# Per-tile row sums around the norms of a four-layer graph block

## What was changed

In a stage with a norm the row sums are made for one node tile at a time, each in one bank of the first pair in turn. TensorE's order becomes: sum 0, conditioning 0, sum 1, conditioning 1, sum 2, transposes 0, conditioning 2, sum 3, transposes 1, conditioning 3, sum 4, transposes 2, conditioning 4, transposes 3. The transposes of tile 4 move into the next column product, between its first and its second half of nodes. VectorE takes each tile from add to shift before the next one; the low parts of tiles 0 to 2 move in between: those of tiles 0 and 1 behind the variance of tiles 2 and 3, that of tile 2 behind the scale of tile 4. The bank plan follows that order, with other banks for the four column blocks of `m1` behind it. SP's two waits name the last tile's sum. The last layer's second product keeps its pairs.

```
--- before.py
+++ after.py
@@ -360,11 +360,18 @@
                         (("t", i, n, 2), one(b, 0)), (("c", i, n, 4), both(a)), (("t", i, n, 3), one(b, 1)),
                         (("t", i, n, 4), one(d, 0))]
             layer = i if n == 2 else i - 1
-            sums = [((name, layer, 0), both(a)), (("c", i, n, 0), both(b)), ((name, layer, 1), both(c)),
-                    (("c", i, n, 1), both(d)), (("c", i, n, 2), both(b)), ((name, layer, 2), one(a, 0))]
-            return sums + [(("t", i, n, 0), one(a, 1)), (("t", i, n, 1), one(c, 0)), (("c", i, n, 3), both(d)),
-                           (("t", i, n, 2), one(c, 1)), (("c", i, n, 4), both(b)), (("t", i, n, 3), one(d, 0)),
-                           (("t", i, n, 4), one(a, 0))]
+
+            def total(t):
+                return ((name, layer, t), one(a, t % 2))
+
+            def factors(t):
+                return (("c", i, n, t), both((b, d)[t % 2]))
+
+            def turned_input(t):
+                return (("t", i, n, t), one(c, t % 2))
+
+            return [total(0), factors(0), total(1), factors(1), total(2), turned_input(0), factors(2),
+                    total(3), turned_input(1), factors(3), total(4), turned_input(2), factors(4), turned_input(3), turned_input(4)]
 
         plan = normed(None, 0, 1, 0, 1, 2, 3)
         turn_slots = [0, 2, 1, 3]
@@ -374,11 +381,11 @@
             z = [turn_slots[(len(keys) + n) % 4] for n in range(4)]
             slots = [z[0], z[1], z[2], z[3]]
             plan += normed("o", i, 2, *slots)
-            after = [slots[1], slots[0], slots[2], slots[3]]
+            after = [slots[0], slots[3], slots[1], slots[2]]
             plan += [(("m1", i, f), both(after[f])) for f in range(FT)]
             if i < LAYERS - 1:
                 plan += normed("m2", i + 1, 1, *after)
-                turn_slots = [after[1], after[0], after[2], after[3]]
+                turn_slots = [after[0], after[3], after[1], after[2]]
             else:
                 plan += [(("m2", i, n), both(after[n])) for n in range(3)]
         a0, a1, a2, a3 = after
@@ -516,7 +523,7 @@
                 if i == LAYERS - 1:
                     B.wait_filled(sp, ("av", i, H1 - 1))
                     load(AW, aw3.partition_broadcast(128), "aw")
-                B.wait_filled(sp, ("o", i, 2))
+                B.wait_filled(sp, ("o", i, NT - 1))
                 if i < LAYERS - 1:
                     load_weight("wq", i + 1)
                 else:
@@ -524,7 +531,7 @@
                 B.wait_filled(sp, ("m1", i, FT - 1))
                 if i < LAYERS - 1:
                     load_weight("wk", i + 1)
-                    B.wait_filled(sp, ("m2", i, 2))
+                    B.wait_filled(sp, ("m2", i, NT - 1))
                     load_weight("wv", i + 1)
                 else:
                     sp.wait_ge(sig("x1_stored"), 32)
@@ -1174,12 +1181,11 @@
                 B.release(key, v.scalar_tensor_tensor(XN[:, t, :], XN[:, t, :], rstd[:, t:t + 1], B.view(key)[:, D:2 * D],
                                                       ALU.mult, ALU.add))
 
-            def mid_low(i, n):
+            def mid_low(i, n, t):
                 low = (YL, YL2)[n - 1]
-                for t in range(NT):
-                    key, tile = ("t", i, n, t), slice(TILE * t, TILE * (t + 1))
-                    dve.wait_ge(sig("input_high"), NT * (2 * i + n - 1) + t + 1)
-                    B.release(key, v.tensor_tensor(low[:, :, tile], B.blocks(key, FT, 128), YH[:, :, tile].bitcast(f32), ALU.subtract))
+                key, tile = ("t", i, n, t), slice(TILE * t, TILE * (t + 1))
+                dve.wait_ge(sig("input_high"), NT * (2 * i + n - 1) + t + 1)
+                B.release(key, v.tensor_tensor(low[:, :, tile], B.blocks(key, FT, 128), YH[:, :, tile].bitcast(f32), ALU.subtract))
 
             def mid_add(key, pair):
                 B.wait_filled(dve, key)
@@ -1193,31 +1199,20 @@
 
             def mid_norm(i, n, name, layer):
 
-                mid_add((name, layer, 0), PAIRS[0])
-                mid_pads(n)
-                mid_stats(0)
-                mid_stats(1)
-                mid_var(i, n, 0)
-                mid_scale(i, n, 0)
-                mid_var(i, n, 1)
-                mid_scale(i, n, 1)
-                mid_shift(i, n, 0)
-                mid_shift(i, n, 1)
-                mid_add((name, layer, 1), PAIRS[1])
-                mid_stats(2)
-                mid_stats(3)
-                mid_var(i, n, 2)
-                mid_scale(i, n, 2)
-                mid_var(i, n, 3)
-                mid_add((name, layer, 2), PAIRS[2])
-                mid_stats(4)
-                mid_shift(i, n, 2)
-                mid_var(i, n, 4)
-                mid_scale(i, n, 3)
-                mid_shift(i, n, 3)
-                mid_scale(i, n, 4)
-                mid_shift(i, n, 4)
-                mid_low(i, n)
+                for t in range(NT):
+                    mid_add((name, layer, t), (t,))
+                    if t == 0:
+                        mid_pads(n)
+                    mid_stats(t)
+                    mid_var(i, n, t)
+                    if t in (2, 3):
+                        mid_low(i, n, t - 2)
+                    mid_scale(i, n, t)
+                    if t == NT - 1:
+                        mid_low(i, n, t - 2)
+                    mid_shift(i, n, t)
+                mid_low(i, n, NT - 2)
+                mid_low(i, n, NT - 1)
 
             mid_pads(1)
             mid_stats(0)
@@ -1229,7 +1224,8 @@
                 if t >= 1:
                     mid_shift(0, 1, t - 1)
             mid_shift(0, 1, NT - 1)
-            mid_low(0, 1)
+            for t in range(NT):
+                mid_low(0, 1, t)
 
             def head_weights(k):
 
@@ -1713,12 +1709,14 @@
 
                     split_columns(B, key, WHIGH[SLOT[name]], WLOW[SLOT[name]], key[2], YH, x_low, lambda c: None, lambda c: None)
 
-                def columns3_by_half(key, name, x_low, n):
+                def columns3_by_half(key, name, x_low, n, between=None):
 
                     B.claim(pe, key)
                     part = slice(128 * key[2], 128 * (key[2] + 1))
                     high, low, out_view = WHIGH[SLOT[name]], WLOW[SLOT[name]], B.view(key, 128)
                     for place, lo, tiles in ((0, 0, 3), (512, HALF_W, NT)):
+                        if tiles == NT and between:
+                            between()
                         pe.wait_ge(sig("input_high"), NT * (2 * i + n - 1) + tiles)
                         now, cols_ = slice(place, place + HALF_W), slice(lo, lo + HALF_W)
                         for c in range(FT):
@@ -1731,27 +1729,23 @@
 
                 def rows3_normed(name, weight, high, low, ready, bias, i2, n2):
 
-                    def rows3(n):
-                        split_rows_pair(B, (name, i, n), PAIRS[n], high, low, WHIGH[SLOT[weight]], WLOW[SLOT[weight]],
+                    def rows3(n, tiles):
+                        split_rows_pair(B, (name, i, n), tiles, high, low, WHIGH[SLOT[weight]], WLOW[SLOT[weight]],
                                         ready if n == 0 else None, bias)
-                    rows3(0)
                     if i2 is None:
-                        rows3(1)
-                        rows3(2)
+                        for n, pair in enumerate(PAIRS):
+                            rows3(n, pair)
                         return
+                    rows3(0, (0,))
                     pe.wait_ge(sig("cond_parts_ready"), i2 + 1)
                     condition(i2, n2, 0)
-                    rows3(1)
+                    rows3(1, (1,))
                     condition(i2, n2, 1)
-                    condition(i2, n2, 2)
-                    rows3(2)
-                    turn_input(i2, n2, 0)
-                    turn_input(i2, n2, 1)
-                    condition(i2, n2, 3)
-                    turn_input(i2, n2, 2)
-                    condition(i2, n2, 4)
-                    turn_input(i2, n2, 3)
-                    turn_input(i2, n2, 4)
+                    for t in range(2, NT):
+                        rows3(t, (t,))
+                        turn_input(i2, n2, t - 2)
+                        condition(i2, n2, t)
+                    turn_input(i2, n2, NT - 2)
 
                 def make_scores(h):
                     pe.wait_ge(sig("query_key_low"), H1 * i + (h + 1))
@@ -1775,7 +1769,7 @@
                                 out_of_psum(B, "pt", i, h)))
 
                 arrived("wq")
-                columns3_by_half(("q", i, 0), "wq", YL, 1)
+                columns3_by_half(("q", i, 0), "wq", YL, 1, (lambda: turn_input(i, 1, NT - 1)) if i else None)
                 arrived("wk")
                 columns3(("k", i, 0), "wk", YL)
                 columns3(("q", i, 1), "wq", YL)
@@ -1803,7 +1797,7 @@
                 arrived("wo")
                 rows3_normed("o", "wo", OH, OL, out_of_psum(B, "av", i), 2 + 2 * i, i, 2)
                 arrived("m1")
```

(2 more changed lines are left out.)

## What the kernel has to compute

```
def _cond_layer_norm(x, cond, sw, sb, bw, bb):
    mu = mean(x); var = var(x)
    xn = (x - mu) * rsqrt(var + EPS)
    return xn * (1.0 + cond @ sw + sb) + (cond @ bw + bb)

for i in range(4):
    y = _cond_layer_norm(x, cond, s1_w[i], ...)
    y = _sparse_attention(y, src, dst, wq[i], ..., wo[i], bo[i])   # 4 heads, ends in out @ wo + bo
    x = x + y
    y = _cond_layer_norm(x, cond, s2_w[i], ...)
    y = relu(y @ m_w1[i] + m_b1[i]) @ m_w2[i] + m_b2[i]
    x = x + y
```

## Where the time went without the edit

| | us |
|---|---|
| median of 3 runs | 1411.88 (1409.07 to 1411.92) |
| the profiled execution | 1411.01 |
| its span in the profile | 1409.2 |
| the second block's layers within it | about 590 to 1230 |
| mean granted clock of TensorE over the span | 0.913 |

### Profiler output for the unedited kernel

How to read it: one execution, slowest core, us unless ns; L and a number is a source line. 1 busy time by engine, 2 the same in 40 slices (tenths; PEclk the granted TensorE clock), 3 DMA queues, 4 the chain that set the end, 5 groups by cost and what they waited for, 6 DMA issues and landing times.

```text
span 1409.2 us, 15094 instructions
## 1 busy us (share of the span) xinstructions
PE 1185.5 (84%) x5730; PEld 898.2 (64%) x5730; DVE 865.6 (61%) x1524; ACT 459.5 (33%) x677; POOL 269.0 (19%) x313
## 2 busy tenths in 40 slices
PE   5977934655978999699999998899989998879883
PEld 2644612323547987598678877698678976646552
DVE  6786833244657255667556566656656666955885
ACT  1111820000004452246234453155233351315771
POOL 1155038888821000100100001100000001110001
PEclk9998967677989999799999999999999999868897
DMA  5235653532013221211010200112011211100001
GB/s 175 66 95 143 215 167 104 116 90 61 5 35 132 84 67 60 104 60 61 22 38 31 98 24 31 60 44 78 1 60 31 97 45 45 37 0 1 1 1 37
DMA packets 47749, 92.39 MB, mean 66 GB/s; under 512 B 17171, under 2 KB 17571, under 8 KB 46389
## 3 DMA queue, kind: packets, MB, share of 16 engines
q1 hardware_dynamic: 27184, 70.20, 15.5%
q0 software_dynamic: 20480, 20.99, 6.3%
HBM read 73.08 MB, written 17.91 MB: 65 GB/s over the span
## 4 chain that ended last, share of the span: by engine, by line
PE 63%; DVE 14%; POOL 8%; issue 5%; ACT 5%; DMA 3%; SPq 0%; DVEq 0%; POOLq 0%; ACTq 0%
PE ps L1465 14%; PE ps L1518 14%; PE ps L1493 9%; PE ps L1498 5%; POOL arena L571 4%; PE ps L1650 4%; PE ps L1552 4%; POOL logit_ring L577 4%; PE ps L1622 3%; DMA logits_scratch<-arena 2%; PE ps L1598 2%; PE ps L1481 2%; DVE arena L1174 1%; ACT arena L765 1%; DVE weight_low L1144 1%
## 5 line engine op out<-in xcount | busy, mean ns | idle before, releaser
L1465 PE MATMUL ps<-arena 125*128 125x314 f32 (+5 forms) x820 | 232.9, 441 | 4.4 <-ACT arena L655 3.4
L1622 PE MATMUL ps<-arena 125*125 125x512 f32 x192 | 133.7, 792 | 90.5 <-DVE arena L1042 73.2
L1465 PEld LDWEIGHTS ps<-arena 125*128 125x128 f32 (+5 forms) x820 | 146.2, 182 | 80.6 <-issue 12.8
L553 POOL TENSOR_TENSOR var_eps<-mean_var,ln_consts 125x1 f32<-125x1 f32 x70 | 15.9, 226 | 939.7 <-DVE mean_var L1160 582.7
L577 POOL DMA_INDIRECT logit_ring<-logits_scratch,pair_idx x80 | 104.0, 1300 | 88.3 <-DMA logits_scratch<-arena 64.2
L571 POOL DMA_INDIRECT arena<-value_scratch,src_idx x80 | 105.4, 1318 | 41.1 <-issue 23.7
L1622 PEld LDWEIGHTS ps<-arena 125*125 125x125 f32 x192 | 36.5, 237 | 93.0 <-issue 92.9
L1552 PE MATMUL ps<-ident,arena 125*125 125x125 f32 x625 | 81.0, 284 | 15.6 <-ACT arena L841 7.7
L1552 PEld LDWEIGHTS ps<-ident,arena 125*125 125x125 f32 x625 | 75.9, 195 | 25.1 <-ACT arena L841 9.0
L1623 PEld LDWEIGHTS ps<-arena 125*125 125x125 f32 x192 | 44.2, 230 | 62.9 <-issue 62.9
L1493 PE MATMUL ps<-input_high,weight_high 128*128 128x314 f32 x320 | 73.0, 309 | 2.4 <-DVE weight_low L1144 2.4
(11 more groups left out here) (269 smaller groups left out, 2663.4 us busy)
## 6 DMA issues: line engine op xcount, KB each, us to landing
logits_scratch<-arena SPq DMA_DIRECT2D x5, 2187.5 KB
arena<-in_m_w SPq DMA_DIRECT2D x8, 1024.0 KB, 6.4
arena<-in_w_up SPq DMA_DIRECT2D x4, 1024.0 KB, 5.2
arena<-in_w_down SPq DMA_DIRECT2D x4, 1024.0 KB, 7.5
arena<-in_wq SPq DMA_DIRECT2D x4, 1024.0 KB, 5.2
arena<-in_wk SPq DMA_DIRECT2D x4, 1024.0 KB, 5.3
arena<-in_wv SPq DMA_DIRECT2D x4, 1024.0 KB, 5.4
arena<-in_wo SPq DMA_DIRECT2D x4, 1024.0 KB, 5.3
```

Source lines behind the costliest of these rows:

```text
L1465: last = mm(out_view[:, place:place + HALF_W], w, r[:, lo:lo + HALF_W], start=n == 0, stop=n == len(pairs) - 1 and not open_end)
L1622: mm(ps[0:TILE, 512 * j:512 * j + 512], onehot, VG[slot][:, u, :], start=False, stop=True, skip_group_check=True)
```

## A guess before measuring

TensorE was taken as the bound of a layer apart from its waits for VectorE. Seven stages falling from 208.4 to 187.7 us save 20.7: 1411.01 - 20.7 = 1390.3, put at 1391 for the runs' median, range 1384 to 1403.

## Timing with the edit

New time over old: 0.9862, so faster.

The changed kernel takes 1392.38 us (median of 4 runs, 1390.56 to 1392.83) against 1411.9 before (4 runs): ratio 0.9862, 95% interval 0.9846 to 0.9878. The forecast was 1391 us, between 1384 and 1403. The profiled execution is 1390.56 us, its span 1388.7, 20.5 shorter than before.

A forecast was written before the change was run, and what follows sets the result against it.

The forecast's parts named there:

- The sum of seven stages: Four output-sum (o) and three second-perceptron (m2) stages: 4 x 26.3 + 3 x 27.5 = 187.7 us against 208.4.
- the period 4.20: TensorE's time per node tile in a stage: sum 3.25, transposes 0.43 and conditioning 0.52, 4.20 us.
- X = 19.19: End of sum 4, the last tile's sum, forecast 19.19 us after the stage's start; tail times count from it.
- VectorE's margin of 0.6: Per node tile VectorE's work, 3.6 us with a low part, is 0.6 shorter than TensorE's 4.20, so TensorE paces.
- The split of wk: End of m2 stages: TensorE waits for VectorE's split of wk, 0.8 us before, forecast 1.1 after the change.
- the tail's stops: TensorE's two stops around the last transposes at each stage's end, forecast about 0.7 and 0.9 us.
- The late start in the o stages of layers 0 to 2: Conditioning weights hold VectorE there; the first sum's handling lags 1.5 us, gone by the fourth tile.
- rival (a): The clock falls in the stage's tail instead of the third sum: 1.55 us a stage, 1392 to 1401; chance 0.2.
- Rival (b): VectorE paces the stage through a wait not shown in the rows before: 1404 us; chance 0.08.
- rival (d): The stage's end stays, hanging on the last tile's chain from add to shift: 6.0 us gained, 1405; chance 0.06.
- Rival (c): Slower: sums 3 and 4, behind transposes, run at 1.2 GHz; 31 us, 1421; chance 0.03.
- the wait of the third conditioning: TensorE's wait for the shift that frees the conditioning's banks, 1.57 us per stage, 11.0 in seven; forecast to go.

The follow-up runs named there:

- the first experiment: The kernel before with conditioning 2 made after sum 2 instead of ahead of it, pairs and tail kept: 1411.78 us, 0.9996 of before.
- the second: The changed kernel with tile 4's transposes ahead of the next column product instead of between its halves: 1400.17 us, 0.9915 of before.

## Looking back

### Why the prediction was right

The bound. That TensorE paces the stage up to its tail held; in the tail it stops for VectorE and, as worked out, for ScalarE's copy of tile 4. The list of waits named the stages that could move. The sum of seven stages was 187.7 us, measured 187.9. That the whole came within 1.4 us as well is in part luck: what lies outside the stages moved by 1.6 and -1.4 us here and nearly cancelled, and the profiles of the experiments differ there by up to 8 us.

Its terms. A sum of 3.25 us, measured 3.24 to 3.28; the period 4.20, measured 4.20; X = 19.19, measured 19.2 to 19.3; VectorE's margin of 0.6, measured 0.57 to 0.59 where transposes stand between the sums, but 0.27 and 0.39 ahead of tiles 1 and 2, where the prediction has no margin of its own. Tile 4's shift was put at X + 3.15 and its transposes at X + 4.05: 740.90 and 741.78 are X + 3.1 and X + 4.0. The second half was due at X + 5.4 and began at 743.08, X + 5.3. The split of wk costs 0.91 and not 1.1 of waiting, and the tail's stops 0.5 and 0.68 rather than 0.7 and 0.9. That is a matter of counting: the profile counts a stop from the end of the product ahead, and I had counted from its step (four transposes: 0.62 long at 741.78, a step of 0.43). As VectorE and ScalarE end these waits, TensorE goes on when it was forecast to, within 0.1 us. The m2 stages gained 3.5 us, the o stages 2.1 (3.7 in layer 0), much as forecast. The weight loads, put at nothing, show no wait in TensorE's list.

The late start in the o stages of layers 0 to 2, a lag of 1.5 us to be made up by the fourth tile, was made up: these three stages are as long as layer 3's, which has none. One operation more per tile takes that away.

The clock. No stage of the changed kernel shows a granted clock under 1.00, so rival (a) did not come. A fall in the tail does occur, though: the two kernels with a stop of 2.55 or 2.6 us show it there, the one with an operation more per tile in two stages, and the one with two more in all seven. Rival (b) falls by the list of waits, in which no stop of TensorE for a shift is left, and rival (d) by the table: the stages end 2.1 to 3.7 us sooner. Rival (c) falls by the window above: 1.00 over sums 0 to 4 with eight transposes among them. The Trainium skill, TensorE: Matmul & The Clock Gate, section Part 4: PE-mode transpose, says that the full clock does not engage for transposes; this stretch, at 1.00 from end to end, does not show it.

What the prediction put badly is how the gain is made up. It said that the wait of the third conditioning goes, and rival (d)'s sum counts 7 x 1.57 and 4 x 1.55 us as things that are won by it. The first experiment removes exactly this wait and its median wins nothing: the stop comes back longer at tile 2's transposes, with the slow clock behind it. The rows put the gain on VectorE's side: before, it stood 3.66 us for a pair of sums and the conditioning behind them, and then had the rest of the stage in one unbroken queue, while TensorE stood; in tiles, its work lies under the next sum. The experiments bear this out for the stop, the margin and the place of the last transposes; none of them changes the size of the sums alone or VectorE's order alone, so what each of these two gives is not shown. The forecast came out because the stage was worked through to its end on both engines, and not summed from removed waits.

### What to carry to other kernels

A wait that is listed is worth what the next wait leaves of it: follow the queue of the engine that releases it to the end of the stage before you count it. Hand over work in pieces so small that the receiving engine's time per piece is below the giver's, and look at how much below (here 0.6 of 4.2 us); then only the last piece's chain is left at the end, and there work that needs only the earlier pieces can cover it. Where a stop of TensorE is merged or moved, look at the granted clock behind its new place, and in code that nobody touched before crediting a new order with a gain there.

### What the runs showed of the hardware that I had not expected

In these profiles the slow clock stands behind TensorE's longer stops, though not behind each of them: behind 1.57 us it fell in four of seven stages of the kernel before, behind 2.6 us in all seven of the first experiment, behind 2.55 in the four o stages and none of the three m2 stages of the second, and behind stops of 0.5, 0.68 and 0.91 us in none of the changed kernel's. Identical code behind the last layer ran at a mean granted clock of 0.84, 0.91 or 1.00 over the same 55 us (1.00 and 0.91 in two profiles of one kernel, 0.84 in all others), and that part took 198.9 us at 1.00 and 204.8 to 207.0 in the other ten profiles. A change of a few us in a kernel with such stretches has to be read from its own stages.
